# Linear attention of a graph layer: from chunks of 512 nodes with broadcast denominators to blocks of 128 nodes with denominators as extra columns

## The edit

- The transposed inputs go to DRAM from each table block, and come back for the queries, four blocks a time, in two buffers; the VectorE copy and its SBUF are gone.
- The linear attention runs in blocks of 128 nodes with nodes on the partitions. The context has four more columns for each half of the heads, the key sums, so a product with 132 columns brings values and denominators together. VectorE clamps and inverts 8 columns, scales 256, TensorE turns the block over, ScalarE takes it, TensorE projects it. The three steps are staggered over three blocks, all unrolled.
- The first six table blocks are unrolled on ScalarE and VectorE, and the first destination one-hots (`square_dst(0)`, `dst_one_hots(0)`, `square(0)`, `one_hots(0)`) and the break sums and type one-hots are placed between them.
- The one-hots of the messages have two buffers instead of three, and each turn of the edge loop makes those of its own next group; the loop's body has six turns instead of three. GpSimd clears the accumulator early.

```diff
-        ctx_bd = sb("ctx_bd", [P, FC, P])
-        ks_bd = sb("ks_bd", [P, FC, P])
+        ctxk = sb("ctxk", [P, FC, P + 4])
...
 # sync engine, in store_rows
+                sp.wait_ge(S("xnT_ready"), b + 1)
+                sp.dma_start(xnT_d.ap()[ds(b * P, P), :], xnT[:, s, :, :].rearrange("p c n -> p (c n)")).then_inc(S("xnT_stored"), 16)
...
+            def load_xq(qn):
+                if qn >= 2:
+                    sp.wait_ge(S("q_ps"), (qn - 1) * FC)
+                k = min(4, NB - qn * 4)
+                for j in range(k):
+                    b = qn * 4 + j
+                    sp.dma_start(xq[qn % 2][:, :, j * P:(j + 1) * P], xnT_d.ap()[b * P:(b + 1) * P, :].rearrange("p (c n) -> p c n", c=FC)).then_inc(S(f"xq_here{qn % 2}"), 16)
+            sp.wait_ge(S("xnT_stored"), 16 * NB)
+            load_xq(0)
...
 # scalar engine
+            for b in range(PEEL):
+                block_work(b, b % 2)
+                if b == 0:
+                    act.wait_ge(S("brk_taken"), -(-NSG // 3))
+                    square_dst(0)
+                if b == 1:
+                    dst_one_hots(0)
+                if b == 2:
+                    act.wait_ge(S("cols_taken"), 4)
+                    square(0, 0, 0, SG // 2)
+                if b == 3:
+                    square(0, 0, SG // 2, SG)
+                if b == 4:
+                    one_hots(0, 0)
...
+            def elu_parts(qn):
+                for c in range(FC):
+                    act.wait_ge(S("q_ps"), qn * FC + c + 1)
+                    s_.activation(qT[:, qn % 2, c, 0:width(qn)], pb[c][:, 0:width(qn)], ACT.Relu).then_inc(S("qrelu_ready"), 1)
+                    act.wait_ge(S("q_ready"), qn * FC + c)
+                    s_.activation(q_exp[:, 0:width(qn)], pb[c][:, 0:width(qn)], ACT.Exp).then_inc(S("qexp_ready"), 1)
+
+            def take_turned(b):
+                act.wait_ge(S("attT_ps"), b + 1)
+                s_.activation(attT_lin[:, b % 2, :, :].rearrange("p c n -> p (c n)"), pb[4 + b % 2][:, 0:FC * P], ACT.Copy).then_inc(S("attT_ready"), 1)
...
+            elu_parts(0)
 # then the copies into ctxk, and after them
+            for b in range(NB):
+                if b % 4 == 0 and b // 4 + 1 < NCH:
+                    elu_parts(b // 4 + 1)
+                take_turned(b)
...
 # tensor engine
+            def attend(b):
...
+                for c in range(FC):
+                    ins = mm(pb[2 + b % 2][0:m, c * (P + 4):(c + 1) * (P + 4)], qT[:, b // 4 % 2, c, at:at + m], ctxk[:, c, :], start=True, stop=True)
...
+            queries(0)
+            pe.wait_ge(S("ctx_ready"), 1)
+            for b in range(NB + 2):
+                if b < NB:
+                    if b % 4 == 0 and b // 4 + 1 < NCH:
+                        queries(b // 4 + 1)
+                    attend(b)
+                if 1 <= b <= NB:
+                    turn_over(b - 1)
+                if b >= 2:
+                    project(b - 2)
...
 # vector engine, in block_work
-                dve.wait_ge(S("xnT_ready"), b + 1)
-                cp(xnT_all[:, :, ds(b * P, P)], xnT[:, s, :, :]).then_inc(S("xnT_kept"), 1)
...
+            def scale_att(b):
...
+                own.link(ts(den_lin[0:m, s, :, :], parts[:, :, P:P + 4], 1e-6, None, ALU.max))
+                own.link(v.reciprocal(den_lin[0:m, s, :, :], den_lin[0:m, s, :, :]))
+                tt(att_lin[0:m, s, :].rearrange("p (c h d) -> p c h d", c=FC, d=D), parts[:, :, 0:P].rearrange("p c (h d) -> p c h d", d=D),
+                   den_lin[0:m, s, :, :].unsqueeze(3).to_broadcast([m, FC, P // D, D]), ALU.mult).then_inc(S("att_scaled"), 1)
...
+            elu(0)
+            for b in range(NB + 2):
+                if b < NB:
+                    scale_att(b)
+                    if b % 4 == 1 and b // 4 + 1 < NCH:
+                        elu(b // 4 + 1)
+                if b >= 2:
+                    add_lin(b - 2)
```

More of the change, by code:

```diff
@@ L167, in build @@
         spare = sb("spare", [P, 2048])
-        oh = [t.rearrange("p (t d) -> p t d", t=SG) for t in (weights[:, 0:2048], weights[:, 2048:4096], spare[:, :])]
+        oh = [t.rearrange("p (t d) -> p t d", t=SG) for t in (weights[:, 0:2048], spare[:, :])]
         nat = weights[:, 0:2048]
@@ L176, in build @@
         wx_nat, wfx = nat[:, 0:1024].rearrange("p (c k) -> p c k", c=FC), nat[:, 1024:2048].rearrange("p (c k) -> p c k", c=FC)
+        xq = [t.rearrange("p (c n) -> p c n", c=FC) for t in (spare[:, 1024:2048], weights[:, 2560:3584])]
         wout = weights[:, 2560:3584].rearrange("p (c k) -> p c k", k=F)
@@ L194, in build @@
         vones = mixing([P, 2, FC, P + 1])
-        ctx_bd = sb("ctx_bd", [P, FC, P])
-        ks_bd = sb("ks_bd", [P, FC, P])
+        ctxk = sb("ctxk", [P, FC, P + 4])
         ctx_sb = sb("ctx_sb", [P, FC, P + 1])
[L198 to L205, removed]
+        spread = mixing([P, 1024])
+        qT = work[:, 0:2048].rearrange("p (s c n) -> p s c n", s=2, c=FC)
+        q_exp = work[:, 4900:5412]
+        att_lin = sb("att_lin", [P, 2, FC * P])
+        attT_lin = sb("attT_lin", [P, 2, FC, P])
+        den_lin = sb("den_lin", [P, 2, FC, 4])
         bproj_r, bout_r = kphi[0:1, 0, :], kphi[0:1, 1, :]
-        iota_i = qT0[:, 0, :].bitcast(I32)
-        spread = attT[:, :, :].rearrange("p c n -> p (c n)")
+        iota_i = kmin[:, :, :].rearrange("p s f -> p (s f)").bitcast(I32)
         SLOTS = 18
-        LOOPS = (NSG - 3) // 3
+        LOOPS = (NSG - 3) // 6
         idle = sb("idle", [P, 2])
-        ohT = edging([P, SG, P])
         sel = edging([P, R, SG, H])
@@ L286, in build @@
         DVE_BLOCKS = 16
-        NCH = FULL * P // 512
+        PEEL = 6
+        NCH = -(-NB // 4)
+        last_block = lambda b: TAIL if b == NB - 1 else P
+        width = lambda qn: min(512, N - qn * 512)
         block = ctx.enter_context(nc.Block())
@@ L323, in _, with load_dst @@
             sp.dma_start(dstl_d.ap().rearrange("(c p) e -> p c e", p=P), step_row[:, :, C_DST:C_DST + P]).then_inc(S("dstl_stored"), 16)
+            def load_dst(n):
+                if n >= 1:
+                    sp.wait_ge(S("dst_bc_taken"), n)
+                sp.dma_start(dst_bc[:, :, :].rearrange("p t e -> p (t e)"), bass.AP(dstl_d, n * SG * P, [[0, P], [1, SG * P]])).then_inc(S("dst_bc_here"), 16)
+            sp.wait_ge(S("dstl_stored"), 16)
+            load_dst(0)
             def store_rows(b, s):
+                sp.wait_ge(S("xnT_ready"), b + 1)
+                sp.dma_start(xnT_d.ap()[ds(b * P, P), :], xnT[:, s, :, :].rearrange("p c n -> p (c n)")).then_inc(S("xnT_stored"), 16)
                 for k in range(2):
@@ L335, in _ @@
             store_rows(FULL, 0)
+            def load_xq(qn):
[7 more added lines that the diff above has]
+            load_xq(0)
+            sp.wait_ge(S("kv_ps"), NB)
+            load_xq(1)
+            load_dst(1)
+            for qn in range(2, NCH):
+                load_xq(qn)
             def load_ffn(sem_, jobs):
@@ L342, in _ @@
             tiled = lambda name: a[name].rearrange("(c p) k -> p c k", p=P)
[L344 to L351, removed]
+            load_dst(2)
+            sp.wait_ge(S("lin_added"), NB + 2)
             sp.wait_ge(S("slice2_zeroed"), 1)
@@ L425, in _ @@
                                      bass.IndirectOffsetOnAxis(tcol_i[:, 3, c:c + 1].bitcast(U32), 0)).then_inc(S("steps_here"), 16)
+            pool.wait_ge(S("dstl_stored"), 16)
+            pool.wait_ge(S("cols_taken"), 4)
+            pool.wait_ge(S("brk_taken"), -(-NSG // 3))
+            g.memset(arena2[:, :], 0.0).then_inc(S("acc_zeroed"), 1)
             pool.wait_ge(S("xnT_ps"), NB)
@@ L442, in gather @@
                                          bass.IndirectOffsetOnAxis(idxT[:, k:k + 1].bitcast(U32), 0)).then_inc(S(f"rows_here{g_ % 3}"), 16)
[L443 to L447, removed]
+            for g_ in range(NSG):
                 gather(g_)
@@ L532, in _ @@
             take_transposes(0, 0)
[L533 to L549, removed]
             def square(n, so, t0, t1):
                 if t0 == 0:
-                    act.wait_ge(S("msg_ps"), (n + 1) * SG)
+                    act.wait_ge(S("msg_ps"), (n + 2) * SG)
                 for t in range(t0, t1):
@@ L559, in one_hots @@
                 s_.activation(oh[so], oh[so], ACT.Relu, bias=ones[:, 0:1], scale=-1.0).then_inc(S("oh_ready"), 1)
[L561 to L573, removed]
             def square_dst(n):
@@ new lines, in _ @@
+            with act.Fori(0, (FULL - PEEL) // 2) as i:
+                for s in range(2):
+                    block_work(i * 2 + s + PEEL, s)
+            block_work(FULL, 0, last=True)
+            def elu_parts(qn):
[4 more added lines that the diff above has]
+                    s_.activation(q_exp[:, 0:width(qn)], pb[c][:, 0:width(qn)], ACT.Exp).then_inc(S("qexp_ready"), 1)
@@ new lines, in take_turned @@
+            def take_turned(b):
+                act.wait_ge(S("attT_ps"), b + 1)
```

(177 more changed lines are left out.)

55 lines of the change are left out of this document (27 added, 28 removed).

## The program it belongs to

```python
xn = _layernorm(x, axis=-1)
x = x + gnn(xn, ...) + mix(xn)
x = x + ffn(_layernorm(x, axis=-1))

def mix(x):                                   # h = 8 heads, d = 32
    q, k, v = x @ Wq.T, x @ Wk.T, x @ Wv.T    # split into heads
    q, k = elu(q) + 1.0, elu(k) + 1.0
    k_sum = k.sum(axis=2)
    D_inv = 1.0 / maximum(einsum('bhnd,bhd->bhn', q, k_sum), 1e-6)
    context = einsum('bhnd,bhne->bhde', k, v)
    attn = einsum('bhnd,bhde->bhne', q, context) * D_inv[..., None]
    return attn.reshape(B, N, C) @ Wproj.T + bproj
```

## The kernel as it stood

| what | value |
|---|---|
| time, median of 3 | 1208.58 us (1207.26 to 1211.95) |
| the profiled execution, time and span | 1210.42 us, 1208.1 us |
| busy PE / DVE / ACT / POOL | 986.6 / 761.3 / 581.4 / 486.0 us |
| last table block, PE (L801) starts its last 24 matmuls | 306.38 us |
| first product of the linear stage (L828) | 323.44 us |
| first one-hots of the edge loop (L578) | 402.48 us |
| window 110 to 200 us (table stage) | PE 90.00 of 90 us busy, DVE 26.01, ACT 36.07 |
| window 350 to 370 us (linear stage) | PE 19.40 of 20 us busy, DVE 19.48, ACT 3.52 |
| window 700 to 900 us (edge loop) | PE 153.55 of 200 us busy, DVE 162.62, ACT 129.10, POOL 147.34 |

### Its profile

The page is one execution under the profiler, slowest core; times in us unless marked ns, Lnnn a source line. Parts: engine busy times, 40 slices in busy tenths (PEclk is TensorE's granted clock), DMA queues, the critical chain, the costliest instruction groups (busy, mean ns, idle before and its releaser), DMA issues.

```text
span 1208.1 us, 17903 instructions
## 1 busy us (share of the span) xinstructions
PE 986.6 (82%) x4694; PEld 731.8 (61%) x4695; DVE 761.3 (63%) x1614; ACT 581.4 (48%) x1344; POOL 486.0 (40%) x515
## 2 busy tenths in 40 slices
PE   3999999999697697887777787777777737998798
PEld 2877777777354575665656565656566412433587
DVE  3622222224699267878888877878788885777233
ACT  2234343432323366666666656666665015774143
POOL 3100000003474207777777767777775051333000
PEclk9799999999798669899999989999999868999599
DMA  8122222222331315445454545454552100000011
GB/s 263 47 108 107 107 107 107 107 107 108 102 103 36 117 37 180 140 148 158 141 178 138 177 125 177 141 174 141 157 162 78 35 18 0 0 0 1 1 52 54
DMA packets 42400, 125.10 MB, mean 104 GB/s; under 512 B 9731, under 2 KB 21249, under 8 KB 35842
## 3 DMA queue, kind: packets, MB, share of 16 engines
q0 software_dynamic: 20288, 57.31, 17.2%
q1 hardware_dynamic: 18366, 64.28, 13.7%
q10 hardware_dynamic: 3716, 3.15, 0.8%
HBM read 93.16 MB, written 31.55 MB: 103 GB/s over the span
## 4 chain that ended last, share of the span: by engine, by line
PE 57%; DVE 25%; issue 6%; ACT 5%; DVEq 4%; POOL 2%; SPq 1%; DMA 0%; ACTq 0%; POOLq 0%
PE bank L801 15%; PE bank L895 10%; DVE arena L1260 5%; PE bank L866 5%; PE bank L880 4%; PE bank L1057 4%; PE bank L790 3%; DVE work L1220 3%; DVE arena L1251 3%; DVE work L1182 3%; DVE work L1229 2%; DVEq L51 2%; PE bank L977 2%; PE bank L984 2%; ACT work L670 2%
## 5 line engine op out<-in xcount | busy, mean ns | idle before, releaser
L441 POOL DMA_INDIRECT arena<-table,idxT x416 | 400.0, 961 | 200.8 <-issue 116.4
L1260 DVE TENSOR_TENSOR arena<-arena,bank 128x264 f32 x416 | 177.8, 427 | 73.0 <-PE bank L895 59.9
L895 PE MATMUL bank<-arena,weights 128*128 128x264 f32 x576 | 165.7, 422 | 40.1 <-DVE arena L1260 25.2
L801 PE MATMUL bank<-arena,spare 128*128 128x264 f32 x800 | 190.2, 392 | 7.1 <-ACT arena L527 7.1
L801 PEld LDWEIGHTS bank<-arena,spare 128*128 128x128 f32 x800 | 149.6, 192 | 31.2 <-ACT arena L527 7.5
L895 PEld LDWEIGHTS bank<-arena,weights 128*128 128x128 f32 x576 | 104.3, 201 | 63.5 <-DVE arena L1260 30.1
L866 PE MATMUL bank<-adst,work 128*128 x832 | 112.1, 293 | 18.4 <-issue 18.4
L1154 DVE COPY arena<-bank 128x264 f32<-128x264 f32 x100 | 43.2, 432 | 131.6 <-PE bank L801 131.6
L1251 DVE TENSOR_TENSOR arena<-arena,bank 128x1024 f32<-128x1024 f32 x104 | 124.8, 1202 | 1.7 <-ACT arena L624 1.1
L866 PEld LDWEIGHTS bank<-adst,work 128*128 128x128 f32 x832 | 108.0, 210 | 27.1 <-issue 26.1
L429 POOL TENSOR_TENSOR x_sb<-x_sb,bproj_b 128x6400 f32<-128x6400 f32 x1 | 13.7, 13698 | 253.8 <-PE bank L783 253.8
(11 more groups left out here) (268 smaller groups left out, 1512.4 us busy)
## 6 DMA issues: line engine op xcount, KB each, us to landing
dst_bc<-dstl SPq DMA_DIRECT2D x26, 1024.0 KB, 5.3
table<-arena SPq DMA_DIRECT2D x25, 1056.0 KB, 3.9
arena<-table,idxT POOLq DMA_INDIRECT x416
x_sb<-in_x SPq DMA_DIRECT2D x1, 3072.0 KB
out<-spare SPq DMA_DIRECT2D x24, 128.0 KB
arena<-in_L_gnn_W ACTq DMA_DIRECT2D x1, 2048.0 KB
tiles<-arena SPq DMA_DIRECT2D x1, 1032.0 KB, 5.8
weights<-in_L_mix_Wkv ACTq DMA_DIRECT2D x1, 512.0 KB
```

The costliest lines, as they stand in the source:

```text
L441: g.indirect_dma_start(rows[:, g_ % 3, t, :], None, table_rows, bass.IndirectOffsetOnAxis(idxT[:, k:k + 1].bitcast(U32), 0)).then_inc(S(f" ...
L801: ins = mm(pb[2 + r % 2][:, 0:ROW], xnT[:, s, c, :], w_t[:, c, r, :], start=(c == 0), stop=(c == FC - 1))
L895: mm(sums[(u * SG + t) % 3][:, 0:ROW], oh[mo][:, t, :], rows[:, slot, t, :], start=True, stop=True).then_inc(S("msg_ps"), 1)
L1260: tt(at, at, sums[(u * SG + t) % 3][:, 0:ROW], ALU.add).wait_op(S("acc_added"), added_before, "sem-ge").then_inc(S("acc_added"), 1)
```

## Measured

The edit cost 0.94% of the run time.

The changed kernel takes 1220.22 us (median of 6 runs, 1216.39 to 1226.40), the kernel before in the same session 1208.95 us (6 runs, 1207.26 to 1211.95). The ratio is 1.0094, 95% interval 1.0065 to 1.0123: about 11 us slower. Ratios here leave out disturbed executions, so one can differ a little from the quotient of two medians. The profiled execution has a span of 1217.0 us, 8.9 us above the 1208.1 us of before.

A forecast was written before the change was run, and what follows sets the result against it. The prediction took VectorE to bound the linear stage's four-block chunks and the edge loop's turn to stay unchanged. Its terms, 7 - 3 - 7 + 22 + 4.5 = 23.5 us saved, gave 1185 us, between 1168 and 1200.

The forecast's parts named there:

- The four terms that were counted: Between the last table matmuls and the edge loop's start: 7 - 3 - 7 + 22 + 4.5 = 23.5 us saved.
- its largest term: Linear stage: VectorE's work per four blocks falls from 10.8 to about 8.5 us, some 22 us less in all.
- The last table block: End of table stage: dropping VectorE's 10.00 us copy saves about 7 us; work moved into first six blocks costs 3.
- The head of the linear stage: Last table matmul to first attend: about 7 us later, for inputs back from DRAM and context copies behind ScalarE's exponentials.
- The stage itself: Linear stage: a four-block chunk is VectorE's, 10.8 us, and becomes about 8.5; some 22 us less in all.
- The first one-hots made early: Linear stage's end: two ScalarE passes of 2.00 us that started only then are made early, 4.5 us less.
- The strongest way to the other side: Linear stage: block loop runs at its chain's latency, about 4 us a block, 100 us not 79, ending near 1222; slower 0.05.

## Looking back

### Why the prediction was wrong

The prediction was 1185 us, 23.5 us less than before, within 1168 to 1200. Measured were 1220.22 us, about 11 us more.

**The main cause: the loop's doubled body on VectorE.** The prediction set the edge loop aside: it "keeps its order, and I expect its turn to stay what it is". The normal turn did stay, at 20.3 us. The step that failed is that nothing was counted for the loop around the turns, though the change makes its body six turns long instead of three. At the two jumps back VectorE's first product stood 4.26 and 3.12 us without anything that the profile shows it to wait for, TensorE waited 5.16 and 4.87 us for it and then ran part of the turn at 1.2 GHz, and the two turns took 27.8 and 30.5 us instead of 20.3. In all the loop took 534.96 us instead of 511.48. With VectorE's body alone put back to three turns, the changed kernel took 1198.4 us; with VectorE's body alone made six turns, the kernel before went from 1209.2 to 1233.4 us.

The wait is for code: in all four long waits, two in the changed kernel and two in the kernel before with VectorE at six turns, lies one packet of the code queue q14, and the product starts 1.95 to 1.98 us after the packet does. In turns 6 to 17 of the loop there are 13 and 14 such packets in these two kernels, and 1 each in the kernel before and in the changed kernel with VectorE at three turns. The profile does not say which engine a packet is for; that it is VectorE follows from its body being all that was changed in either pair. The Trainium skill, page "Runtime: NRT & Kernel Launch", section "Instruction fetch mechanics", says that a taken branch to a page outside a window of two has to fetch that page before it goes on. The traces agree: the waits of 4.26 and 3.12 us stand behind the jumps alone. They show that three turns on VectorE stay and six do not; where between lies the limit, no run here shows.

**The four terms that were counted** come to 13 us up to ScalarE's first copy in the edge loop, not 23.5. With VectorE at three turns the kernel ends 10.8 us under the kernel before (1209.19 less 1198.37). So the rewrite does save time, but under half of what was counted, and its largest term for another reason than the one given:

- *The last table block: 7 us less for the copy that was stuck, 3 more for work moved into the first blocks, net 4.* The last table matmul ends at 310.2 instead of 314.4 us, 4.25 earlier, but that this meets the forecast is luck. The last block gained 9.8 us (its 32 table matmuls take 7.34 us from first to last instead of 17.16): the wait of 7.11 us, and 2.7 us because the 24 matmuls behind it had run slowly, in 8.06 us. The moved work cost 3.2 us, as forecast (the first five blocks take 53.0 us instead of 49.8). And the table stage began 2.3 us later, at 60.79 instead of 58.45 us, a difference that comes without this change too: in the kernel before with only VectorE's edge loop altered it began at 61.49. The copy took 10.00 us until GpSimd's 13.70 us addition ended; without it the same addition disturbs none of VectorE's 0.43 us copies out of PSUM. This bears on the Trainium skill, page "GPSIMD Engine Reference", section "Specifications", which says that GpSimd shares its SBUF interfaces with VectorE and contends with some of VectorE's kinds of access; the trace shows one such stall, 10.00 us long.
- *The head of the linear stage, 7 us more, for inputs that come back from DRAM and context copies that stand behind other work.* It was 18 (27.2 instead of 9.0). These two waits added 10 us: TensorE stood 9.40 us for the inputs, whose loads were issued 4.0 us after the last table store, and 5.38 us behind the context copies, where it stood 4.73 us before. Two parts were missed: the first queries ran at the lower clock after the 9.40 us without work (6.31 us for eight matmuls that took 3.70 before), and the second queries, 5.59 us, stand in TensorE's program before the first product, behind the context copies. Of these, 4.3 us only changed sides, since the kernel before ran its second queries inside the stage. This is the largest error of size.
- *The stage itself, 22 us less, because a chunk of four blocks is VectorE's and falls from 10.8 to 8.5 us.* This step failed, though the sum looks near: from the first product to the end of the last addition it took 61.2 us instead of 79.0, 18 less. VectorE's 6.2 us for four blocks were foreseen, but four chunks in the middle took 42.9 us instead of 43.5. TensorE already was as busy as VectorE before (19.40 and 19.48 of 20 us), and it sets the pace after, busy 18.59 of 20 us. The saving came at the ends: 7.5 us ahead of these four chunks, 4.3 of them the second queries that had moved into the head, and 9.7 us behind them. There, in the kernel before, TensorE waited 2.81, 3.79 and 1.84 us for VectorE's products behind the reciprocals and ran two projections in 6.48 and 5.41 us instead of 3.62.
- *The first one-hots made early, 4.5 us less.* They gave 5.7: the edge loop's first matmuls start 0.3 us before the last addition ends instead of 5.4 after it. Another 3.3 us came up to the first copy of the edge loop, which nobody had counted: those 32 matmuls took 3.75 us instead of 7.09 (the granted clock was 1.00 from 380 to 400 us; before it was 0.83 from 390 to 400 us and 0.68 from 400 to 410).

Together 4.25 - 18.15 + 17.84 + 5.68 + 3.33 = 12.95 us, which is what the start of the edge loop moved forward. The strongest way to the other side that the prediction named, a block loop at 4 us a block, did not come; a block took 2.7 us (10.73 / 4). That the measured 1220 us lies near the 1222 us given for it is chance, and by the prediction's own terms that sum would have been 1228 us (1208.6 - 7 + 3 + 7 + 21 - 4.5): the 7 us of the head are missing in it. The kernel became slower in a way that had not been named.

### What to carry to other kernels

When a change alters how many turns a hardware loop's body holds, count the jumps and look at the first instruction behind each: a wait at "issue" of several microseconds there, at the jumps only and with a packet of the code queue in it, says that the body no longer stays in place. Each engine has its own loop, so the body can be cut on the one engine whose code is long, and unrolling all of it was no slower here than short bodies (1190.9 and 1192.3 us). And before an engine is relieved, sum up the others in the same stretch: VectorE's 10.8 us became 6.2, but the chunk went only from 10.9 to 10.7 because TensorE had been busy 19.40 of 20 us all along.

### What the runs showed of the hardware that was not expected

- A stall of 3.1 to 4.3 us on VectorE cost a turn 7.5 to 10.2 us: TensorE stood for about 5 us and was then granted 1.2 GHz for a part of the turn (mean 0.75 and 0.66 over the two turns). The longer turn had the shorter stall.
- The amount of code that comes in did not decide the waits: with all 26 turns unrolled 0.76 MB came in, and no wait of VectorE at "issue" was longer than 0.6 us.
- A jump back in a body of three turns is not always nearly free. Of the 17 turns behind such a jump of VectorE in three traces (the kernel before, and the changed kernel with bodies of three on VectorE or on all three engines), 11 take 20.8 to 20.9 us instead of 20.3 to 20.4, and 6 take 23.8 to 23.9 us at a granted clock of 0.78 to 0.79. In the kernel before TensorE's wait for the first product is alike in both kinds (0.99 to 1.02 us), so what picks them stays open; in steady turns TensorE is busy 15.6 of 20.3 us.
- Turns with a lowered clock also come without a jump or a long wait directly in front of them: 24.2 and 23.3 us in the changed kernel after the second jump. With all turns unrolled, four turns of 21.6 to 22.2 us have a granted clock of 0.84 to 0.85.
